# Additions of the late one-hot steps by VectorE from PSUM, two steps behind the one-hots

## The edit

In both tails VectorE does the additions itself, straight from the PSUM bank; its loop builds the one-hots of step k + 2 and then adds step k. ScalarE only loads rows, GpSimd has no work in the tails, and TensorE waits for the addition of eight steps ago, where it waited for the copy of eight steps ago.

```diff
-                    if alone and not (isinstance(s, int) and s < EARLY + 2):
-                        pe.wait_ge(p["moved"], k - 7 - 4 * EARLY)
+                        pe.wait_ge(p["added"], k - 7)
...
-            def late_adds(p):
-                with pool.Fori(EARLY // 2, SETS // 2) as i:
-                    for v in range(2):
-                        for n in range(4):
-                            add(pool, nc.gpsimd, p, 8 * i + 4 * v + n, "moved", moved[:, 4 * v + n])
...
-                        for n in range(4):
-                            k = 8 * i + 4 * v + n
-                            act.wait_ge(p["mm"], k + 1)
-                            act.wait_ge(p["added"], k - 7)
-                            nc.scalar.activation(moved[:, 4 * v + n, :, 0:cols], uslot(n, v, True)[:, :, 0:cols], ACT.Copy).then_inc(p["moved"], 1)
-                            if n % 2 and not last:
-                                load_step(act, p, k + 8, n, v)
+                        for n in (1, 3):
+                            act.wait_ge(p["mm"], 8 * i + 4 * v + n + 1)
+                            load_step(act, p, 8 * i + 4 * v + n + 8, n, v)
...
-                with dve.Fori(EARLY, SETS) as s:
-                    for n in range(4):
-                        dve.wait_ge(p["mm"], 4 * s + n - 3)
-                        for t in range(2):
-                            last = V.tensor_scalar(onehot[:, n, t, :], node_of16[:, :], at(rel[:, t, :], 4 * s + n), None, ALU.is_equal)
-                        last.then_inc(p["built"], 1)
+                def build_late(k, n):
+                    dve.wait_ge(p["mm"], k - 3)
+                    for t in range(2):
+                        last = V.tensor_scalar(onehot[:, n, t, :], node_of16[:, :], at(rel[:, t, :], k), None, ALU.is_equal)
+                    last.then_inc(p["built"], 1)
+
+                def eight(i, last):
+                    for v in range(2):
+                        for n in range(4):
+                            j = 4 * v + n
+                            if not (last and j >= 6):
+                                build_late(8 * i + j + 2, (n + 2) % 4)
+                            add(dve, V, p, 8 * i + j, "mm", uslot(n, v, True))
+                for n in range(2):
+                    build_late(4 * EARLY + n, n)
+                with dve.Fori(EARLY // 2, SETS // 2 - 1) as i:
+                    eight(i, False)
+                eight(SETS // 2 - 1, True)
```

More of the change, by code:

```diff
@@ L213, in gnn_kernel @@
         parts3 = [t.rearrange("p (n s r) -> p n s r", s=3, r=R) for t in parts3_w]
-        moved = work[:, 6160:6160 + 8 * Q * R].rearrange("p (k q r) -> p k q r", q=Q, r=R)
         bank = [ctx.enter_context(nc.psum_tensor(f"bank{i}", [P, 512], F32)) for i in range(8)]
@@ L228, in gnn_kernel @@
         S = {n: sem("s_" + n) for n in names}
-        ph = [{n: sem(f"s_{n}_{p}") for n in "rows_ready hi mid_in mid parts_ready built mm moved added".split()} for p in (1, 3)]
+        ph = [{n: sem(f"s_{n}_{p}") for n in "rows_ready hi mid_in mid parts_ready built mm added".split()} for p in (1, 3)]
         for p, k in zip(ph, (1, 3)):
@@ L286, in add @@
         def add(eng, instr, p, k, ready, sums):
-            eng.wait_ge(p[ready], k + 1 - (4 * EARLY if ready == "moved" else 0))
+            eng.wait_ge(p[ready], k + 1)
             w = eng.value_load(at(wtab[0:1, :], k), min_val=0, max_val=NW - 1)
@@ L504, in _ @@
             staged(pool, (0, gather1, 4))
-            def late_adds(p):
-                with pool.Fori(EARLY // 2, SETS // 2) as i:
-                    for v in range(2):
-                        for n in range(4):
-                            add(pool, nc.gpsimd, p, 8 * i + 4 * v + n, "moved", moved[:, 4 * v + n])
-            late_adds(ph[0])
             def nodes(b):
@@ L544, in _ @@
             staged(pool, (0, gather3, 4))
-            late_adds(ph[1])
             def add_bias(b, u, i):
@@ L640, in _, with late_loads @@
             nc.scalar.activation(fixs[:, 9:11], fixs[:, 7:9], ACT.Exp).then_inc(S["fix_a"], 1)
-            def late_moves(p):
+            def late_loads(p):
                 act.wait_ge(p["added"], 4 * EARLY)
                 all_stored(act, p)
-                cols = R if p is ph[0] else D
                 for v in range(2):
@@ L649, in late_moves, with two_sets @@
                         load_step(act, p, 4 * (EARLY + v) + n, n, v)
-                def two_sets(i, last):
+                def two_sets(i):
                     for v in range(2):
-                        for n in range(4):
-                            k = 8 * i + 4 * v + n
-                            act.wait_ge(p["mm"], k + 1)
-                            act.wait_ge(p["added"], k - 7)
-                            nc.scalar.activation(moved[:, 4 * v + n, :, 0:cols], uslot(n, v, True)[:, :, 0:cols], ACT.Copy).then_inc(p["moved"], 1)
-                            if n % 2 and not last:
-                                load_step(act, p, k + 8, n, v)
+                        for n in (1, 3):
+                            act.wait_ge(p["mm"], 8 * i + 4 * v + n + 1)
+                            load_step(act, p, 8 * i + 4 * v + n + 8, n, v)
                 with act.Fori(EARLY // 2, SETS // 2 - 2) as i:
-                    two_sets(i, False)
+                    two_sets(i)
                 act.wait_ge(S["fix_store"], 16)
-                two_sets(SETS // 2 - 2, False)
-                two_sets(SETS // 2 - 1, True)
-            late_moves(ph[0])
+                two_sets(SETS // 2 - 2)
+            late_loads(ph[0])
             nc.scalar.preload_act_table_set("sqrt_and_others")
@@ L724, in _ @@
             staged(act, (2, middle_part(ph[1], rows3, parts3), 2), (1, weight_rows, 4))
-            late_moves(ph[1])
+            late_loads(ph[1])
             act.wait_ge(ph[1]["added"], STEPS)
```

## What the kernel has to compute

```python
# layer 0
m = node_feats[src] + edge_feats
a = softmax of m over the edges of each dst
agg = segment_sum(m * a, dst)
x = layernorm(x + relu(agg @ W.T + b) + x)
# layer 1
norm = dinv[src] * ew * dinv[dst]
msg = (x @ W1.T)[src] * norm[:, None]
out = segment_sum(msg, dst) + bias
x = layernorm(x + prelu(out))
```

## Where the time went without the edit

| what | value |
|---|---|
| time, median of 3 | 1866.08 us |
| profiled execution, its own time | 1867.77 us |
| its span in the trace | 1865.6 us |
| busy: PE / DVE / ACT / POOL | 983.1 / 1397.6 / 910.5 / 1313.3 us |
| L294 additions by POOL | 240, 194.7 us busy |
| L657 copies by ACT | 240, 91.1 us busy |
| L893 one-hots of both tails by DVE | 480, 233.5 us busy |
| PE clock granted, mean of the run | 0.735 of full |
| PE clock granted, 636 to 760 us (first tail) | 0.98 of full |

### Profiler output for the unedited kernel

How to read it: one execution, slowest core, us unless ns; L and a number is a source line. 1 busy time by engine, 2 the same in 40 slices (tenths; PEclk the granted TensorE clock), 3 DMA queues, 4 the chain that set the end, 5 groups by cost and what they waited for, 6 DMA issues and landing times.

```text
span 1865.6 us, 57175 instructions
## 1 busy us (share of the span) xinstructions
PE 983.1 (53%) x16034; PEld 859.2 (46%) x16034; DVE 1397.6 (75%) x2830; ACT 910.5 (49%) x2752; POOL 1313.3 (70%) x1274
## 2 busy tenths in 40 slices
PE   0447786777777699377641545454444399200000
PEld 0335675666666588255541445454444388200000
DVE  2458999999989799899941545455554499599997
ACT  0387676766666433277763332323333233555552
POOL 0777777777775288555547777777777477788886
PEclk9878888888888899665675666666666699655555
DMA  2234555445554333265543444444444343233332
GB/s 58 43 70 113 127 123 128 121 115 121 121 120 107 94 99 99 84 204 202 199 148 78 100 108 102 106 103 105 110 100 114 78 107 101 69 106 102 107 107 83
DMA packets 278209, 204.37 MB, mean 110 GB/s; under 512 B 94470, under 2 KB 246461, under 8 KB 278142
## 3 DMA queue, kind: packets, MB, share of 16 engines
q1 hardware_dynamic: 235774, 165.84, 31.0%
q0 software_dynamic: 25088, 25.74, 8.0%
q10 hardware_dynamic: 17280, 11.99, 2.5%
HBM read 125.32 MB, written 77.73 MB: 109 GB/s over the span
## 4 chain that ended last, share of the span: by engine, by line
POOL 35%; issue 22%; DVE 21%; DMA 5%; ACT 5%; DVEq 4%; PE 3%; POOLq 2%; SPq 2%; ACTq 1%
POOL work L542 20%; POOL acc L294 9%; POOL work L501 3%; DMA work<-in_x 2%; DVE work L928 2%; DVE work L993 2%; DVEq L289 2%; DVE work L1001 2%; DVE acc L1045 2%; DVE onehot L872 2%; DVE work L1040 1%; DVE work L1003 1%; DVE work L929 1%; DVE work L939 1%; DVE acc L987 1%
## 5 line engine op out<-in xcount | busy, mean ns | idle before, releaser
L1096 PE MATMUL bank<-steprow,onehot 128*128 128x65 bf16 (+1 forms) x14208 | 589.0, 207 | 323.0 <-DVE onehot L872 267.5
L1096 PEld LDWEIGHTS bank<-steprow,onehot 128*128 128x128 bf16 x14208 | 557.2, 107 | 355.3 <-DVE acc L294 188.7
L501 POOL DMA_INDIRECT work<-in_x,idx_now x392 | 428.3, 1093 | 164.5 <-issue 113.2
L542 POOL DMA_INDIRECT work<-hs_dram,idx_now x392 | 381.1, 972 | 133.6 <-issue 119.2
L294 POOL TENSOR_TENSOR acc<-acc,work 128x260 f32 (+1 forms) x240 | 194.7, 811 | 111.0 <-ACT work L657 51.5
L719 ACT ACTIVATE work<-work,ewe 128x64 f32<-128x64 f32 x392 | 98.9, 335 | 309.0 <-DMA work<-hs_dram,idx_now 309.0
L900 DVE TENSOR_TENSOR work<-work 128x520 f32<-128x520 f32 x98 | 67.8, 691 | 235.7 <-ACT work L599 235.7
L893 DVE TENSOR_SCALAR onehot<-node_of,rel 128x512 bf16<-128x512 bf16 x480 | 233.5, 564 | 12.1 <-PE bank L1096 11.9
L872 DVE TENSOR_SCALAR onehot<-node_of,rel 128x512 bf16<-128x512 bf16 x704 | 233.6, 374 | 0.0
L294 DVE TENSOR_TENSOR acc<-acc,bank 128x260 f32 (+1 forms) x352 | 148.0, 420 | 62.9 <-issue 54.0
L657 ACT ACTIVATE work<-bank 128x260 f32<-128x260 f32 (+1 forms) x240 | 91.1, 386 | 163.8 <-PE bank L1096 113.5
(11 more groups left out here) (176 smaller groups left out, 1830.6 us busy)
## 6 DMA issues: line engine op xcount, KB each, us to landing
steprow<-rows_dram SPq DMA_DIRECT2D x472, 97.5 KB
rows_dram<-work SPq DMA_DIRECT2D x98, 390.0 KB, 3.7
x_dram<-work SPq DMA_DIRECT2D x49, 256.0 KB, 2.0
hs_dram<-work SPq DMA_DIRECT2D x49, 256.0 KB, 2.2
work<-x_dram SPq DMA_DIRECT2D x49, 256.0 KB, 2.7
work<-in_ef SPq DMA_DIRECT2D x97, 128.0 KB
work<-in_x SPq DMA_DIRECT2D x48, 256.0 KB, 2.8
out<-work SPq DMA_DIRECT2D x48, 256.0 KB, 2.2
```

The costliest lines, as they stand in the source:

```text
L501: nc.gpsimd.indirect_dma_start(g1[u][:, o:o + D], None, x[:, :], bass.IndirectOffsetOnAxis(ap=idx_now[u][:, n:n + 1], axis=0)).then_inc(s_ ...
L542: nc.gpsimd.indirect_dma_start(g3[u][:, n * D:(n + 1) * D], None, hs_d[:, :], bass.IndirectOffsetOnAxis(ap=idx_now[u][:, n:n + 1], axis=0) ...
L1096: last = T.matmul(u[:, q, 0:cols], onehot[:, n, t, q * P:(q + 1) * P], steprow[:, 4 * v + n, t, part, 0:cols], start=(t == 0 and part == 0 ...
```

## Measured

The edit cost 1.9% of the run time.

The kernel after took 1899.37 us (median of 4 runs, 1896.28 to 1900.79) against 1865.87 us for the kernel before: ratio 1.0191, 95% interval 1.0175 to 1.0206. It is slower by 33 us. The profiled execution took 1896.28 us, its span 1894.4 us.

The account below looks back on a forecast made before the run. GpSimd's additions were taken to pace the tails at 1.01 us a step. 108 x 0.13 = 14 us plus about 3.5 us at the end, 17.5 us a tail, 35 us less 2 us for hiccups, gave 1833 us, range 1822 to 1850.

Parts of the forecast that it names:

- one-hots were held up by GpSimd: Tails before: VectorE's one-hots average 586 ns against about 0.3 us each elsewhere, read as held up while GpSimd adds.
- TensorE was not the limit: Tails: 24 weight loads, one step, take 0.83 us with 0.19 us idle ahead; twelve steps took 11.19 us without a gap.
- the first twelve steps of a tail: Start of each tail: these steps stay TensorE's and save nothing; only the other 108 gain.
- A step of 0.88 us: Other 108 steps of each tail: 0.86 us plus loop overhead and some TensorE waits, saving 108 x 0.13 = 14 us.
- three rows: Places where VectorE already alternates addition and one-hot pair: additions start 0.86 us apart, the pair between takes 0.61 us.
- 17.5 us for each: Saving per tail: 14 us from the steps plus about 3.5 us at the end; the second taken to gain as much.
- The share of the loop: Turns of the loops in the tails: 2 us for hiccups in all; loop overhead otherwise within the 0.88 us step.
- GpSimd's backlog of 5.18 us: End of the tail: VectorE's wait for GpSimd gives way to last matmuls and one addition, saving about 3.5 us.
- The way to slower that was named: Tails: addition waits for its step's matmuls, holding back one-hots; at 1.10 us a step about 1880 us; slower 0.06.

## Looking back

### Why the prediction was wrong

The kernel was forecast at 1833 us and took 1899.37 us. The main cause: VectorE's instruction queue, not its engine, sets the pace of the new loop. Every addition brings along a load of its window's number from `wtab` (0.30 us), the address made of it (0.19 us) and the waits, and with the register work of the one-hots the queue needs 1.125 us a step, plus some 0.47 us at each turn of eight steps: 1.19 us on average in the first tail and 1.21 in the second. GpSimd before did the load and the address in its own queue (0.29 and 0.15 us), beside VectorE, and a step took 1.01 to 1.03 us. With the window's number left out of the late additions (neither loaded nor made into an address) the kernel took 1822.5 us and a step 0.86 us.

- **That one-hots were held up by GpSimd, and would be quick without it: right.** Before, the 480 late one-hots took 233.5 us, 586 ns each in the first tail, with single ones up to 899 ns, though half of them took about 346 ns. After, with no GpSimd work beside them, they take 347 ns on average, 146.0 us in all. In the trace of before, between 640 and 740 us, 98 one-hots are long, one beside each GpSimd addition: such a one-hot lasts 0.82 us, starts 0.16 us after the addition of 0.83 us and ends 0.15 us behind it, and the other one of the step takes 0.34 us. The line's record in the trace before (duration min/median/max):

```profile
L893 DVE TENSOR_SCALAR onehot<-node_of,rel x480: 339/346/899, 629.8 to 1599.0; 128x512 bf16<-128x512 bf16 x160
```

  The overlap fits a one-hot that is held until GpSimd's addition ends; by what it is held was not tested.

- **That TensorE was not the limit: right.** With the window's number left out, 2746 matmuls ran in 100 us, 114 steps, against 100 steps before and 84 after. TensorE had no idle time left there, so a step much shorter than 0.86 us was not to be had.

- **That the first twelve steps of a tail would not change, as TensorE's: right in the time, not quite in the reason.** From the last early addition to the tail's 13th, the first tail took 28.4 us before and 28.9 us after, but 25.3 us with the window's number left out, so TensorE alone did not set that time. That TensorE's clock was still rising there is right: before, the granted clock was 0.50 of full from 632 to 636 us, 0.74 from 636 to 640 and 1.00 from 640 on.

- **A step of 0.88 us, from three rows where addition and pair alternate at 0.86 us: this is the step that failed.** The prediction counted the engine's instructions and had 0.02 us for everything else, nothing for the register work in VectorE's queue; a step took 1.19 us in the first tail and 1.21 us in the second. For 108 steps of each tail, 0.31 and 0.33 us more are 69 us, and the forecast missed by 66. The engine's part is right: with the window's number left out, 0.86 us was measured and the tails were 19.6 and 20.5 us shorter than before, where the prediction had 17.5 us for each. But the three rows were from a place where the queue was not the limit. They belong to the last early steps, which are written out with constant step numbers, so they have less register work: the trace before has the queue come round in 0.85 us there (1455.99 to 1456.84), with four records in place of the seven of the listing, though the load and its address are among them. A burst of four in a loop before the first tail shows the other reason: it comes after scans of 1.28 us, and the queue's last record for its first addition (the wait for `added`) starts 1.05 us ahead of that addition (304.30 against 305.35), that for the fourth only 0.10 us ahead (308.30 against 308.40). VectorE's timeline of the kernel before there:

```profile
304.76 0.68 DVE L900 TENSOR_TENSOR work<-work 128x520 f32<-128x520 f32 x1
305.35 0.42 DVE L294 TENSOR_TENSOR acc<-acc,bank 128x260 f32 x1
305.69 0.61 DVE L872 TENSOR_SCALAR onehot<-node_of,rel 128x512 bf16<-128x512 bf16 x2
306.21 0.42 DVE L294 TENSOR_TENSOR acc<-acc,bank 128x260 f32 x1
306.54 0.68 DVE L872 TENSOR_SCALAR onehot<-node_of,rel 128x512 bf16<-128x512 bf16 x2
307.14 0.41 DVE L294 TENSOR_TENSOR acc<-acc,bank 128x260 f32 x1
307.48 0.74 DVE L872 TENSOR_SCALAR onehot<-node_of,rel 128x512 bf16<-128x512 bf16 x2
308.40 0.43 DVE L294 TENSOR_TENSOR acc<-acc,bank 128x260 f32 x1 [0.18 <-issue]
```

  The last row has the 0.18 us that the whole tail after has. Also the page before gave 54.0 us of "issue" ahead of VectorE's 352 additions, a sign that was passed over.

  That the queue works beside the engine is in the listing above: the load and the register operations follow one another without overlap, one round in 1.125 us, while the engine's instructions run beside them.

- **The share of the loop: mis-sized.** The prediction had 2 us in all for the turns of the loops, and 0.02 us a step for loop overhead and waits on TensorE together. The turn costs 1.59 - 1.12 = 0.47 us of pace, and VectorE's loop turns 14 times in a tail: 28 x 0.47 = 13 us.

- **That GpSimd's backlog of 5.18 us at the end goes: right, but small.** After, VectorE is idle 0.42 and 0.68 us ahead of the last two additions, 1.1 us in place of 5.18, and goes on with its next work at 770.83 us.

- **The way to slower that was named, turns with TensorE: not what happened.** Its time of 1880 us has the right direction and 19 us too little, but by chance: its mechanism is excluded. With the additions three steps behind instead of two the kernel took 1901.6 us, no faster; TensorE waits for VectorE (21.2 us in 100), and VectorE's queue comes to its wait for a step's matmuls 0.54 us or more after they have ended. It is the limit that comes next: with VectorE's loop written out, the load behind that wait starts within 0.1 us of the end of the step's matmuls in 167 of the 192 middle steps, and a step takes 0.95 us in place of 0.86.

With only VectorE's loop over the late steps written out, so that step numbers are constants, the same change took 1849.9 us, faster than before (1864.3 us). So the change of engines was worth having, and the queue took it away. What stays open is how the 49 us between the two split up: the turns account for about 13 us by the trace, the constant waits and addresses for the rest, less what the waits for TensorE take back; none of them was run alone. That GpSimd's chain set the pace before is read from the chain of waits and was not tested by a run.

### What to carry to other kernels

Before work with a dynamic address is moved to another engine, add up that engine's queue (loads, register operations, waits, loop turns) as well as its busy time, for one full step in the very kind of loop in which it will run. Here a step inside a turn took the larger of the two sums: 1.125 us of queue against 0.86 us of engine in the kernel after, and the engine's 0.86 us where the load and its address were left out. A wait for another engine that stood ahead of a load in the queue came on top of it (0.95 us a step in place of 0.86), and whether it goes when the load stands ahead of the wait, or when the additions run further behind, was not run on the written-out loop. The back-to-back stretches misled here: one had its step numbers as constants (0.85 us of queue a step in place of 1.125), in the other the queue's lead of 1.05 us was down to 0.10 us at the fourth addition. Such a stretch is worth something as evidence if it is longer than the lead lasts and has registers for step numbers where the new one has. The mark of this limit was idle time put down to "issue" on an engine that others wait for (97.6 us ahead of VectorE's additions after, 54.0 before), and writing the loop out is a cheap first test: here it took off 49 us.

### What the runs showed of the hardware

- In VectorE's queue in the kernel after, the load of the window's number from `wtab` (L287, TENSOR_LOAD, 592 times) took 0.302 us in the median, and the record behind it, taken for the address, 0.190 us.
- In GpSimd's queue in the kernel before, the same load (L289, TENSOR_LOAD, 240 times) took 0.288 us in the median, and the record behind it 0.152 us. The views of that line, VectorE's after and GpSimd's before:

```profile
L287 DVEq TENSOR_LOAD <-wtab x592: 297/302/667, 155.0 to 1638.9; - x198
L289 POOLq TENSOR_LOAD <-wtab x240: 282/288/503, 636.6 to 1609.4; - x120
```

- A turn of VectorE's loop of eight steps made the step around it 0.47 us longer in the first tail of the kernel after (1.59 us in place of 1.12). With the window's number left out, the queue 0.38 to 0.42 us ahead, it did not show: the middle 96 steps of each tail, turns included, took 0.86 us each.
- Moving the load to another place in the same queue did not hide it (1911.9 us against 1899.4 us).
